# Masking the diagonal tiles of a maximum pass on VectorE in place of TensorE, in an eight-core transformer kernel

### Which function is being tuned?

```python
rel = einsum('bhqd,ld->bhql', q + u, r)
scores = (einsum('bhqd,bhkd->bhqk', q, k) + _rel_shift(rel, S, S)) * HEAD_DIM ** -0.5
mask = arange(S)[None, :] > arange(S)[:, None]          # a key behind the query is not seen
scores = where(mask, NEG, scores)
p = softmax(scores, axis=-1)
ctx = einsum('bhqk,bhkd->bhqd', p, v)
```

### Which lines change?

The mask matmul of the diagonal items is left out. GpSimd makes a table `unseen` once, 128 x 512: zeros, and in its last 128 columns -1e30 wherever the key lies behind the query. On a diagonal item VectorE runs, for each of its heads, one `tensor_tensor_reduce` that adds the last columns of the table to the scores and takes the maximum of the sum, where it ran one `tensor_reduce` for all heads of the bank. Other items are as before, and so is the mask in the `B` steps. The durations from which the list of steps is made aren't altered. The DMA scratch size of the program is set to 1024.

```diff
@@ a new helper; the planner calls it with the value it computed before
+def on_diagonal(u, st):
+    return st >= keys_of(u) - TPC
@@ memory
         identb = sb("identb", [P, P], BF16)
+        unseen = sb("unseen", [P, BANK])
@@ GpSimd, at the start
+            pool.memset(unseen[:, :], 0.0).then_inc(s("pool_zero"), 1)
...
+            pool.affine_select(out=unseen[:, BANK - P:], in_=unseen[:, BANK - P:], compare_op=ALU.is_ge, fill=NEG, base=0,
+                               pattern=[[-1, P]], channel_multiplier=1).then_inc(s("unseen_set"), 1)
@@ TensorE, step A
-                        first_here = y == 0 or not diagonal
                         if whole:
                             mm = pe.matmul(out[:, 0:whole].rearrange("p (j t) -> p j t", t=CW), queries,
                                            kst[0:KDOT, l % 2, k0 // CW:(k0 + whole) // CW, head, :],
-                                           start=first_here, stop=w > whole or not diagonal)
+                                           start=True, stop=True)
                         if w > whole:
                             mm = pe.matmul(out[:, whole:w], queries,
                                            kst[0:KDOT, l % 2, (k0 + whole) // CW, head, 0:w - whole],
-                                           start=first_here, stop=not diagonal)
-                    if diagonal:
-
-                        mm = pe.matmul(b[:, 0:n * w].rearrange("p (y t) -> p y t", y=n)[:, :, w - P:], bmask[:, :],
-                                       identb[:, :].unsqueeze(1).to_broadcast([P, n, P]), start=False, stop=True)
+                                           start=True, stop=True)
                     mm.then_inc(s("bank_full"), 1)
@@ VectorE, step A
-                    out = (mxa if diagonal else mxb)[:, u % ABUF, first:first + n, x]
-                    ins = dve.tensor_reduce(out, bank_of(step)[:, 0:n * w].rearrange("p (h t) -> p h t", h=n),
-                                            AX_X, ALU.max)
+                    if diagonal:
+                        if fresh(dve, "unseen_set", 1):
+                            dve.wait_ge(s("unseen_set"), 1)
+                        for y in range(n):
+                            block = bank_of(step)[:, y * w:(y + 1) * w]
+                            ins = dve.tensor_tensor_reduce(block, block, unseen[:, BANK - w:], 1.0, LEAST, ALU.add,
+                                                           ALU.max, mxa[:, u % ABUF, first + y, x:x + 1])
+                    else:
+                        out = mxb[:, u % ABUF, first:first + n, x]
+                        ins = dve.tensor_reduce(out, bank_of(step)[:, 0:n * w].rearrange("p (h t) -> p h t", h=n),
+                                                AX_X, ALU.max)
                     ins.then_inc(free(step), 1)
@@ host
-    nc = bacc.Bacc("TRN2", target_bir_lowering=False, num_devices=1)
+    nc = bacc.Bacc("TRN2", target_bir_lowering=False, num_devices=1, dynamic_dma_scratch_size=1024)
```

More of the change, by code:

```diff
@@ L39 @@
 NEG = -1.0e30
+LEAST = -3.0e38
 GROUPS = [(2, 2, 1, 65), (1, 4, 2, 1), (0, 6, 3, 0)]
@@ L301, in make_plan @@
         for st in tile_order(c):
-            full, diagonal = st < keys_of(u) - 1, st >= keys_of(u) - TPC
+            full, diagonal = st < keys_of(u) - 1, on_diagonal(u, st)
             deps = [(("M2", u), ROW_IN)] if st == tile_order(c)[0] else []
@@ L806, in _ @@
             pool.memset(bmask[:, :], 0.0).then_inc(s("pool_zero"), 1)
-            if fresh(pool, "pool_zero", 3):
-                pool.wait_ge(s("pool_zero"), 3)
+            pool.memset(unseen[:, :], 0.0).then_inc(s("pool_zero"), 1)
+            if fresh(pool, "pool_zero", 4):
+                pool.wait_ge(s("pool_zero"), 4)
             pool.affine_select(out=ident[:, :], in_=ident[:, :], compare_op=ALU.not_equal, fill=1.0, base=0,
@@ L1146, in _ @@
                     w = CW if st < keys_of(u) - 1 else P
-                    diagonal = st >= keys_of(u) - TPC
+                    diagonal = on_diagonal(u, st)
                     for r in range(GH):
```

### Where does the old version spend its time?

The page is one execution under the profiler, slowest core; times in us unless marked ns, Lnnn a source line. Parts: engine busy times, 40 slices in busy tenths (PEclk is TensorE's granted clock), DMA queues, the critical chain, the costliest instruction groups (busy, mean ns, idle before and its releaser), DMA issues.

```text
span 836.4 us, 17726 instructions; the slowest of 8 cores (833.9 to 836.4 us)
## 1 busy us (share of the span) xinstructions
PE 768.0 (92%) x7226; PEld 505.9 (60%) x7226; DVE 577.4 (69%) x1401; ACT 487.7 (58%) x696; POOL 149.8 (18%) x297
## 2 busy tenths in 40 slices
PE   2579999999999999999899999999999999898998
PEld 1345655666665665666566556667656566564687
DVE  4689688775777778867787777677878633366744
ACT  2114755676656756666466665666766764467642
POOL 4230330213112331221211311211310001000000
PEclk9769999999999999999999999999999999999999
DMA  3861352003210232020220240240210011000011
GB/s 96 221 164 41 84 145 51 21 1 101 54 52 30 68 96 68 10 79 3 69 68 1 75 98 2 55 134 1 55 32 3 25 61 43 17 1 1 2 56 40
DMA packets 34512, 46.53 MB, mean 56 GB/s; under 512 B 5850, under 2 KB 30320, under 8 KB 31472
## 3 DMA queue, kind: packets, MB, share of 16 engines
q1 hardware_dynamic: 32416, 41.67, 18.7%
q10 hardware_dynamic: 2016, 3.74, 1.7%
HBM read 35.56 MB, written 9.57 MB: 54 GB/s over the span
## 4 chain that ended last, share of the span: by engine, by line
PE 70%; DVE 14%; ACT 6%; issue 3%; POOL 2%; DMA 2%; SPq 2%; DVEq 0%; POOLq 0%; ACTq 0%
PE ctxb L1178 13%; PE scores L1149 12%; PE bank L1115 10%; PE bank L1220 3%; DVE mxb L1509 3%; PE scores L1210 3%; PE scores L1155 3%; DVE mxa L1509 3%; PE bank L1361 3%; ACT prob L947 3%; PE bank L1124 2%; PE scores L1336 2%; PE bank L1084 2%; SPq L699 2%; PE bank L1256 2%
## 5 line engine op out<-in xcount | busy, mean ns | idle before, releaser
L947 ACT ACTIVATE prob<-scores 128x1024 f32<-128x1024 f32 x320 | 287.9, 938 | 173.2 <-PE scores L1149 94.4
L1509 DVE TENSOR_REDUCE mxa<-bank 128x1 f32<-128x512 f32 (+3 forms) x352 | 207.2, 634 | 40.5 <-PE bank L1124 39.5
L1115 PE MATMUL bank<-kst,qst 96*128 96x512 bf16 (+1 forms) x640 | 188.7, 346 | 8.1 <-DVE mxb L1509 2.5
L1509 DVE TENSOR_REDUCE mxb<-bank 128x1 f32<-128x512 f32 x256 | 164.3, 683 | 38.0 <-PE bank L1115 36.7
L1149 PE MATMUL scores<-qst,kst 98*128 98x256 bf16 (+1 forms) x1280 | 186.1, 262 | 2.1 <-ACT prob L947 2.0
L1178 PE MATMUL ctxb<-prob,vst 128*18 128x256 f32 (+1 forms) x2560 | 153.4, 361 | 0.3
L1149 PEld LDWEIGHTS scores<-qst,kst 98*128 98x128 bf16 x1280 | 118.5, 98 | 38.7 <-ACT prob L947 5.5
L1115 PEld LDWEIGHTS bank<-kst,qst 96*128 96x128 bf16 x640 | 59.6, 99 | 73.7 <-issue 26.4
L1178 PEld LDWEIGHTS ctxb<-prob,vst 128*18 128x18 f32 x2560 | 59.3, 97 | 63.9 <-issue 30.9
L1124 PE MATMUL bank<-identb,bmask 128*128 128x128 bf16 (+2 forms) x352 | 88.2, 250 | 0.0
L1155 PE MATMUL scores<-bmask,identb 128*128 128x256 bf16 x256 | 67.0, 275 | 0.0
(11 more groups left out here) (195 smaller groups left out, 1038.4 us busy)
## 6 DMA issues: line engine op xcount, KB each, us to landing
scr<-parts SPq DMA_DIRECT2D x48, 128.0 KB, 1.9
qst<-scr SPq DMA_DIRECT2D x16, 384.0 KB
qst<-scr SPq DMA_DIRECT2D x16, 256.0 KB
wall<-in_moe SPq DMA_DIRECT2D x14, 224.0 KB, 2.6
scr<-parts SPq DMA_DIRECT2D x48, 64.0 KB, 1.7
kst<-scr SPq DMA_DIRECT2D x16, 192.0 KB
qst<-scr SPq DMA_DIRECT2D x16, 128.0 KB
kst<-scr SPq DMA_DIRECT2D x16, 128.0 KB
```

Source lines behind the costliest of these rows:

```text
L947: act.activation(prob[:, e % PBUF, :, 0:w], scores[n % 2][:, :, 0:w], ACT.Exp, scale=SCALE0).then_inc(s("scores_free"), 1)
L1115: mm = pe.matmul(out[:, 0:whole].rearrange("p (j t) -> p j t", t=CW), queries, kst[0:KDOT, l % 2, k0 // CW:(k0 + whole) // CW, head, :], s ...
L1509: ins = dve.tensor_reduce(out, bank_of(step)[:, 0:n * w].rearrange("p (h t) -> p h t", h=n), AX_X, ALU.max)
```

### How fast was the old version?

| | |
|---|---|
| time, median of 3 runs (lowest to highest) | 841.66 us (838.63 to 893.16) |
| span of the profiled execution, slowest core | 836.4 us (cores: 833.9 to 836.4) |
| the profiled core's TensorE: matmuls busy, mean granted clock | 768.0 us (92%), 0.980 |
| VectorE busy | 577.4 us (69%) |
| ScalarE busy | 487.7 us (58%) |
| GpSimd busy | 149.8 us (18%) |

### What was expected?

TensorE was taken to set the pace in the maximum pass, with VectorE busy 76%. Some 45 us of VectorE's added work less 17 us for the masks made 28 us more than 841.66: 870 us, range 845 to 902.

### Faster or slower?

Slower: a run takes 0.97% more time than it did.

The changed kernel takes 848.33 us (median of 21 runs), the kernel before 840.54 us (median of 21): the ratio is 1.0097, 95% interval 1.0079 to 1.0115. It is 8 us slower, which is within 2%.

A forecast was written before the change was run, and what follows sets the result against it.

The forecast's parts named there:

- the direction: Whole kernel: slower, by 28 us more; chance 0.71 for slower by over 2%, 0.24 within 2%, 0.05 faster by over 2%.
- The masks are worth 17 us: Maximum pass, TensorE: dropping 352 mask matmuls frees 28 us, of which some 17 us counts by the chain's 2%.
- VectorE gains 107 us: Maximum pass, diagonal items: a fused add and maximum per head, with accumulator read, adds 107 us to VectorE's work.
- the price of 128 columns, 155 ns: VectorE reductions: 128 columns are worth 155 ns, judged from 524 ns for the shortest, of 384 columns, and 679 ns.
- 45 of 107 us show: Maximum pass: TensorE waits for banks at bursts of diagonal items, so some 45 us of VectorE's added 107 us show.
- VectorE's idle time absorbs it all: Maximum pass, other side: VectorE's 152 idle us absorb all added work, TensorE keeps its gain, kernel ends at 825 us.

### Why the prediction had the direction right and the size wrong

The change took 352 mask matmuls off TensorE and gave VectorE a fused add and maximum per head in place of one reduction per bank. Forecast were 870 us, 3.4% slower; measured were 848.33, 0.97% slower, near the lower end of the range of 845 to 902, while 0.71 of the chances stood on a loss of over 2%.

**The cause of the outcome.** The kernel became 8 us slower because the diagonal items that held two or four heads in one bank got two or four operations on VectorE where they had one. With the new form on those alone the kernel was 8.8 us slower (ratio 1.0087); on the one-head items alone it took the time of before (0.9995). With one fused operation over the whole bank in the split items (which leaves out all but one head's maximum) and the masks off TensorE as in the change, it took 838.22 us, a ratio of 0.9949, so the loss was gone. The table on GpSimd and the DMA scratch of 1024 stand in those two kernels as well, so they don't make the loss.

**"The masks are worth 17 us": too high.** With the masks taken away alone, the kernel was 8.3 us faster (by the interval 4.8 to 12.9). The 28 us of TensorE's time were worked out rightly by spacing, but 17 of them were taken as paid because the chain of waits listed 2% of the span under the mask's line. A chain shows which work was last in one execution; take it off and the next wait moves in. Here the waits of TensorE's weight loads for banks that the diagonal reductions free rose from 13.7 to 23.2 us.

**"VectorE gains 107 us": the step that failed.** The fused operation's duration (731 ns) and the accumulator read's (139 ns) were added, and the sum compared with the reduction's duration. Both overlap what follows. By the spacing of starts VectorE gained 36 us (its busy time rose by 31), a third of the forecast. The kernel before had the evidence in its later stage, where the same form already runs:

```profile
727.18 0.70 DVE L1628 CUSTOM_DVE_ANT_0 ctxb<-ctxb,xn 128x512 f32<-128x512 f32 x1
727.79 0.14 DVE L1628 DVE_READ_ACCUMULATOR2_ANT nmax<- 128x1 f32 x1
727.79 0.73 DVE L1628 CUSTOM_DVE_ANT_0 bank<-bank,xn 128x512 f32<-128x512 f32 x1
728.44 0.14 DVE L1628 DVE_READ_ACCUMULATOR2_ANT nmax<- 128x1 f32 x1
```

From 727.79 to 728.44 is 0.65 us, and the read of the first one costs nothing beside it. The matmuls were priced by their spacing, the VectorE instructions by their length; it was the same question. A smaller slip lies in the price of 128 columns, 155 ns: it set the shortest of the reductions of 384 columns, 524 ns, against the median of all, 679 ns, while the spacings of 0.465 and 0.598 us give 133 ns. The Trainium skill, "VectorE: DVE Perf Modes", section "Two Vector instructions with no wait between them", tells that an operation with an accumulator output is two instructions, the main one and a read. The trace shows just that, 512 of each.

**"45 of 107 us show": the share came out, by luck.** With the new form added and the masks left on TensorE, the kernel was 14.7 us slower (9.6 to 17.3), 0.41 of 36 us (0.27 to 0.48); the forecast's share was 0.42, for which it gave no working. In the sum stood 45 us where 14.7 were measured.

**The direction came out because both terms were too large.** With VectorE's term alone put right, the forecast's own share and its 17 us for the masks would have given 0.42 x 36 - 17 = -2 us, a kernel a little faster. The measured terms, 14.7 - 8.3 = 6.4 us, have the right sign and most of the 8 us.

**"VectorE's idle time absorbs it all": no.** That alternative ended at 825 us. VectorE was busy for 497 of 625 us in the stage and had much idle time, but with three banks and a fixed order of steps that time is not where the work comes: the waits of TensorE's weight loads for the diagonal items' banks rose from 13.7 to 36.1 us.

**The clock had a small part.** The eight cores spent 33.8 us of their spans at 1.2 GHz on average before and 50.2 us after. In the run with only the masks gone, cores of one execution differed by 0.11 us per us at the lower clock (0.04 to 0.13 in the other traces); by that measure the clock is an estimated 2 of the 8 us. Core 0, with 37.5 us at the lower clock before and 38.4 after, was slower by 843.4 - 835.8 = 7.6 us all the same. What share of the loss falls at the start wasn't settled: with the first 8 of 64 units as before, the ratio was 1.0057 (1.003 to 1.0085), against the change's 1.0079 to 1.0115.

### What carries over to other kernels?

Price instructions of every engine by the spacing of their starts, as one prices matmuls: durations overlap, and an accumulator read behind a fused operation can be free. When a mask or another small term moves into the consumer's reduction, count the operations: at one operation per bank the move was free here (0.9995 and 0.9949), at one per head it paid 0.12 us of fixed cost for each head. Where two engines pass banks back and forth in a fixed order, don't take a microsecond of either for a whole one: here TensorE's counted 8.3 / 28 = 0.30 (0.17 to 0.46) and VectorE's 0.41 (0.27 to 0.48), so which of them counts more is not shown. Both shares are averages over the kernel. And put each term of a forecast right before trusting its sign: here two errors hid each other.

### What did the runs show of the hardware?

- A fused add and maximum in PSUM with its accumulator read costs, from start to start, 0.249, 0.382, 0.515 and 0.648 us for 128, 256, 384 and 512 columns: 0.12 us and 1.04 ns a column. A plain maximum over 512 columns costs 0.598 us. The page's durations say 0.73 + 0.14 and 0.68.
- TensorE's granted clock fell where VectorE is the fuller engine. Between 40 and 75 us, where VectorE is busy for about 30 of 35 us, the eight cores had a clock of 0.80 to 0.85 before, of 0.71 to 0.76 with the masks kept and the new form added, and of 0.58 to 0.71 in the changed kernel. With only the masks gone the cores of one execution differed: one had 1.00 there, seven 0.62 to 0.72. Over the whole span two of the cores of that execution had 10.8 and 58.7 us at 1.2 GHz, and ended 6.0 us apart.

```profile
40.00:75.00 35.00, 30.17 (x228) 16.17 (x228) 30.81 (x68) 9.16 (x13) 9.23 (x23) 0.80 0.47 120
```

```profile
40.00:75.00 35.00, 28.60 (x159) 12.31 (x160) 31.25 (x127) 8.23 (x11) 9.20 (x23) 0.66 0.51 127
```

These are the rows of core 0 in that stretch, the kernel before and then the changed one: busy us of TensorE, weight loads, VectorE, ScalarE, GpSimd, then the granted clock. TensorE issued 228 matmuls, masks among them, in the one and 159 in the other while VectorE was busy for nearly the same time.
